# A transformer block on one core: VectorE's side work one piece per half key tile, the second rounding step on GpSimd, the weighted sum in the middle of the score products

**Profile.** How to read it: one execution, slowest core, us unless ns; L and a number is a source line. 1 busy time by engine, 2 the same in 40 slices (tenths; PEclk the granted TensorE clock), 3 DMA queues, 4 the chain that set the end, 5 groups by cost and what they waited for, 6 DMA issues and landing times.

```text
span 955.2 us, 13961 instructions
## 1 busy us (share of the span) xinstructions
PE 857.3 (90%) x4954; PEld 339.9 (36%) x4954; DVE 771.5 (81%) x1020; ACT 662.8 (69%) x1321; POOL 358.5 (38%) x389
## 2 busy tenths in 40 slices
PE   5599899999999998999899998999899999999743
PEld 3243233333334432343334433343333433443323
DVE  6598998798988789787988789787989789872354
ACT  6028687778677786778678786778678786878620
POOL 2002223143633347153533347153433345224644
PEclk9659999999899999999999999999999999999975
DMA  3901100220112000310112000310210000000000
GB/s 132 261 1 63 61 13 24 96 65 18 35 34 101 23 24 24 107 39 23 48 43 101 24 24 23 115 39 8 53 35 13 12 24 23 1 2 23 1 11 12
DMA packets 33229, 42.54 MB, mean 45 GB/s; under 512 B 3908, under 2 KB 18696, under 8 KB 33160
## 3 DMA queue, kind: packets, MB, share of 16 engines
q1 hardware_dynamic: 33160, 41.65, 15.0%
HBM read 22.24 MB, written 18.87 MB: 43 GB/s over the span
## 4 chain that ended last, share of the span: by engine, by line
PE 66%; DVE 18%; ACT 7%; issue 5%; POOL 3%; DMA 1%; SPq 0%; POOLq 0%; ACTq 0%; DVEq 0%
PE ring L494 26%; PE o_ps L401 21%; DVE nm L1123 10%; PE ring L401 10%; ACT prob L808 6%; PE ring L398 5%; PE mx L457 4%; DVE gc L1225 1%; DVE tg L1227 1%; ACT osb L659 1%; DMA kparts<-prob 1%; POOL th L961 1%; POOL uc L959 1%; DMA kop<-kparts 0%; DVE nmhl L1132 0%
## 5 line engine op out<-in xcount | busy, mean ns | idle before, releaser
L1123 DVE TENSOR_REDUCE nm<-mx 128x1 f32<-128x1024 f32 x512 | 612.6, 1214 | 114.6 <-PE mx L457 112.3
L808 ACT ACTIVATE prob<-ring 128x512 f32<-128x512 f32 x1024 | 547.3, 601 | 142.3 <-PE ring L494 141.1
L457 PE MATMUL mx<-kop,qop 62*128 62x512 f32 x1024 | 413.0, 476 | 33.0 <-DVE nm L1123 23.1
L494 PE MATMUL ring<-qop,kop 64*128 64x512 f32 x1024 | 404.9, 464 | 21.7 <-ACT prob L808 19.4
L494 PEld LDWEIGHTS ring<-qop,kop 64*128 64x128 f32 x1024 | 171.3, 188 | 325.0 <-ACT prob L808 249.5
L401 PE MATMUL o_ps<-prob,vst 128*9 128x512 f32 x2048 | 274.7, 609 | 0.0
L457 PEld LDWEIGHTS mx<-kop,qop 62*128 62x128 f32 x1024 | 172.3, 194 | 71.1 <-DVE nm L1123 58.6
L946 POOL TENSOR_TENSOR attn<-nsb,rden 128x128 f32<-128x128 f32 x32 | 13.4, 420 | 155.4 <-DVE rden L1138 155.4
L401 PEld LDWEIGHTS o_ps<-prob,vst 128*9 128x9 f32 x2048 | 30.4, 88 | 71.5 <-issue 37.3
L867 POOL TENSOR_TENSOR prs<-pve,negpow 128x4 f32<-128x4 f32 x6 | 6.1, 1017 | 98.9 <-DVE pve L1088 98.9
L860 POOL TENSOR_TENSOR parts<-raw,parts 128x512 f32<-128x512 f32 x12 | 15.3, 1274 | 70.9 <-DVE parts L1095 70.9
(11 more groups left out here) (163 smaller groups left out, 730.4 us busy)
## 6 DMA issues: line engine op xcount, KB each, us to landing
qop<-qparts SPq DMA_DIRECT2D x64, 128.0 KB, 3.9
kop<-kparts SPq DMA_DIRECT2D x32, 256.0 KB, 3.9
kparts<-parts SPq DMA_DIRECT2D x14, 512.0 KB, 3.7
qparts<-parts SPq DMA_DIRECT2D x14, 512.0 KB, 4.2
xin<-in_L_attn_x SPq DMA_DIRECT2D x8, 256.0 KB, 3.3
qop<-shift SPq DMA_DIRECT2D x128, 4.0 KB
xres<-in_L_attn_x SPq DMA_DIRECT2D x8, 256.0 KB, 2.9
out<-res SPq DMA_DIRECT2D x7, 256.0 KB, 3.9
```

The costliest lines, as they stand in the source:

```text
L457: last = nc.tensor.matmul(mxbank(("mx", u))[:, half * 512:(half + 1) * 512], qop[rows, 2 * g + v, q * P:(q + 1) * P].bitcast(F32R), kop[ro ...
L494: nc.tensor.matmul(free(("st", i, kt, idx))[:, :], kop[at:at + SROWS, 2 * g + r // 2, kt * P:(kt + 1) * P].bitcast(F32R), qop[at:at + SROW ...
L808: nc.scalar.activation(prob[:, kt % 2, ORDER[idx], :], ps[:, :], ACT.Exp, scale=SCALE).then_inc(s_emp, 1)
L1123: v.tensor_reduce(nm[:, j % 2, col:col + 1], mxbank(("mx", u))[:, :], AX_X, ALU.max, negate=True).then_inc(s_mxe, 1)
```

**Starting point.**

| | before |
|---|---|
| time, median of 3 (lowest to highest) | 955.92 us (955.76 to 958.38) |
| profiled execution | 956.87 us, its span 955.2 us |
| PE / DVE / ACT / POOL busy | 90% / 81% / 69% / 38% of the span |
| chain that ended last | PE 66%, DVE 18%, ACT 7%, issue 5%, POOL 3% |
| maxima `L1123` on DVE | 612.6 us, 512 of 1,214 ns |
| exponentials `L808` on ACT | 547.3 us, 1,024 of 601 ns |
| mean granted TensorE clock | 0.942 of full |

**Computes.**

```python
h = layernorm(x) * (1 + ca) + sa                  # sa..gb: six rows per batch from silu(c) @ wmod
q, k, v = heads(h @ Wq.T), heads(h @ Wk.T + bk), heads(h @ Wv.T)
attn = softmax(q @ k.T / sqrt(8), axis=-1) @ v    # 16 heads, 1024 x 1024 scores each
x = x + ga * (merge(attn) @ Wo.T + bo)            # ga, gb: magnitude at least 0.25
h = layernorm(x) * (1 + cb) + sb
def fq(x):                                        # blocks of 16 along the last dim
    scale = max(max(abs(xb)) / 6.0, 1e-12)
    return GRID[searchsorted(MID, abs(xb / scale))] * sign(xb) * scale   # 0 .5 1 1.5 2 3 4 6
g, u = fq(h) @ fq(w_gate).T, fq(h) @ fq(w_up).T
x = x + gb * (fq(silu(g) * u) @ fq(w_down).T)
```

**Change tried.** Four things change. VectorE's pieces get other places, so that at most one hangs behind each maximum: the layer-norm statistics of a coming chunk go from the fourth step of a chunk to the first step of the next one (in the first chunk to its third step), and those of the residual start at the end of the first step. The second half of the magic number (multiply and clamp) goes to GpSimd as a `tensor_scalar` for chunks 0 to 6; VectorE keeps the masking (`a_power`, `h_power`). TensorE does the weighted sum of the previous key tile after the second score product of a tile and not after the fourth, and most of its side pieces move from the first half of the tile to the second. Some of GpSimd's and SyncE's lists are put in another order to match, and at the end `final` comes behind the two powers of the last norm.

```diff
@@ -222,26 +222,26 @@
             if c + 2 < NCH:
-                places = ((0, 4, 0), (0, 6, 0), (0, 7, 0), (1, 0, 0)) if c == 0 else ((0, 0, 1), (0, 3, 0), (0, 5, 1), (0, 7, 0))
+                places = ((0, 4, 0), (0, 6, 0), (0, 7, 0), (1, 0, 0)) if c == 0 else ((0, 0, 1), (0, 1, 1), (0, 3, 1), (0, 7, 1))
                 if here in places:
...
             if c >= 1:
-                for key, when in (("T1", (0, 4, 1)), ("O", (0, 6, 0)), ("T2", (2, 0, 1))):
+                for key, when in (("T1", (0, 4, 1)), ("O", (0, 6, 1)), ("T2", (2, 1, 1))):
                     if here == when:
                         return (key, c - 1)
-                places = ((2, 3, 0), (2, 4, 0), (2, 6, 0), (3, 0, 0))
+                places = ((2, 2, 1), (2, 4, 1), (2, 6, 1), (3, 0, 1))
                 if here in places:
                     return ("gate", c - 1, places.index(here))
-                places = ((2, 2, 1), (2, 5, 1), (2, 7, 0), (3, 2, 1))
+                places = ((2, 3, 1), (2, 5, 1), (2, 7, 1), (3, 1, 1))
                 if here in places:
...
             if c >= 2:
-                places = ((1, 3, 0), (1, 4, 0), (1, 6, 0))
+                places = ((1, 3, 1), (1, 4, 1), (1, 6, 1))
                 if here in places:
                     return ("hT", c - 2, places.index(here))
-                if here == (1, 7, 0):
+                if here == (1, 7, 1):
                     return ("down", c - 2)
@@ -259,9 +259,8 @@
                         MN[("mx", 2 * (8 * i + kt + LEAD) + idx // 2)] = len(MN)
-                    if idx == 1 or idx == 3:
-                        if misc(i, kt, idx // 2):
-                            RN[misc(i, kt, idx // 2)] = len(RN)
+                    if idx % 2 == 1 and misc(i, kt, idx // 2):
+                        RN[misc(i, kt, idx // 2)] = len(RN)
         for key in ([("N", STEPS - 1), ("T1", LAST), ("O", LAST), ("hT", LAST - 1, 0), ("hT", LAST - 1, 1), ("hT", LAST - 1, 2),
@@ -372,13 +371,14 @@
                     sp.dma_start(ot_d[:, (c - 2) * QT:(c - 1) * QT, :], res[:, :, :]).then_inc(s_out, 16)
-                if g == 2 and c + 3 < NCH:
-
-                    if c == 0:
-                        sp.wait_ge(s_pxd, 2 * QT)
-                    else:
-                        sp.wait_ge(s_pxn, c)
-                    sp.dma_start(xin[:, (c + 3) % 2], xt_d[:, (c + 3) * QT:(c + 4) * QT, :]).then_inc(s_xin[(c + 3) % 2], 16)
+                if i == 1:
+
+                    sp.wait_ge(s_pxd, 2 * QT)
+                    sp.dma_start(xin[:, 1], xt_d[:, 3 * QT:4 * QT, :]).then_inc(s_xin[1], 16)
+                if g == 2 and c + 4 < NCH:
+
+                    sp.wait_ge(s_pxn, c + 1)
+                    sp.dma_start(xin[:, c % 2], xt_d[:, (c + 4) * QT:(c + 5) * QT, :]).then_inc(s_xin[c % 2], 16)
                 if i + 1 < STEPS:
@@ -612,14 +612,12 @@
                         if idx == 1:
-                            if misc(i, kt, 0):
-                                others(misc(i, kt, 0))
-                    if kt > 0:
-                        weighted(i, kt - 1)
-                    elif i > 0:
-                        weighted(i - 1, KT - 1)
-                    if misc(i, kt, 1):
-                        others(misc(i, kt, 1))
+                            if kt > 0:
+                                weighted(i, kt - 1)
+                            elif i > 0:
+                                weighted(i - 1, KT - 1)
+                        if idx % 2 == 1 and misc(i, kt, idx // 2):
+                            others(misc(i, kt, idx // 2))
@@ -799,13 +797,13 @@
                 for kt in range(KT):
-                    if kt == 1 and i > 0:
-                        o_out(i - 1)
                     for idx in range(NR):
...
                         nc.scalar.activation(prob[:, kt % 2, ORDER[idx], :], ps[:, :], ACT.Exp, scale=SCALE).then_inc(s_emp, 1)
+                        if kt == 0 and idx == NR - 1 and i > 0:
+                            o_out(i - 1)
                         if idx % 2 == 1 and misc(i, kt, idx // 2):
@@ -835,7 +833,7 @@
         def _(pool):
-            tt = nc.gpsimd.tensor_tensor
+            tt, ts = nc.gpsimd.tensor_tensor, nc.gpsimd.tensor_scalar
@@ -912,6 +910,8 @@
                    ALU.mult).then_inc(s_xq0, 1)
+                pool.wait_ge(s_aex, n)
+                ts(amg[:, :], aex[:, :], MAGIC, MAGIC, ALU.mult, ALU.max).then_inc(s_amg, 1)
                 pool.wait_ge(s_amg, n)
@@ -952,6 +952,11 @@
                    hinv[:, blocks(t)].unsqueeze(2).to_broadcast([P, FB, 16]), ALU.mult).then_inc(s_hq0, 1)
+
+            def h_step(t, n):
+                el = quarter(t)
+                pool.wait_ge(s_hex, n)
+                ts(hmg[:, el], hex_[:, el], MAGIC, MAGIC, ALU.mult, ALU.max).then_inc(s_hmg, 1)
@@ -995,6 +1000,8 @@
                     p_lower(c + 2, 0, 2 * c + 6)
+                if c >= 1 and c + 3 < NCH:
+                    p_norm(c + 3)
                 if c == 0:
@@ -1011,19 +1018,21 @@
                     normed(NG * c + 1)
-                    for t in range(3):
+                    for t in (0, 1):
                         gated(f, t, QT * f + t + 1)
...
                         h_scaled(t, 2 * f + 1)
-                    if c + 3 < NCH:
-                        p_norm(c + 3)
+                    gated(f, 2, QT * f + 3)
+                    h_step(0, QT * f + 1)
+                    h_rounded(0, QT * f + 1, QT * f + 1, RN[("hT", f - 1, FT - 1)] + 1 if f > 0 else 0)
+                    gated(f, 3, QT * f + 4)
                     normed(NG * c + 2)
-                    gated(f, 3, QT * f + 4)
-                    for t in (0, 1):
-                        h_rounded(t, QT * f + t + 1, QT * f + t + 1, RN[("hT", f - 1, FT - 1)] + 1 if f > 0 else 0)
+                    h_step(1, QT * f + 2)
+                    h_rounded(1, QT * f + 2, QT * f + 2, 0)
                     for t in (2, 3):
...
                     for t in (2, 3):
+                        h_step(t, QT * f + t + 1)
                         h_rounded(t, QT * f + t + 1, QT * f + t + 1, 0)
@@ -1032,11 +1041,11 @@
             normed(STEPS - 1)
-            final(LAST - 1)
             for h in range(2):
...
                 tt(ars[:, tiles], ave[:, tiles], negpow[:, tiles], ALU.pow).then_inc(s_ars, 1)
+            final(LAST - 1)
             pool.wait_ge(e_an, QT)
@@ -1201,9 +1210,12 @@
-            def a_magic(cols, ready, when, n):
+            def a_power(cols, ready, when, n):
                 dve.wait_ge(ready, when)
                 v.tensor_scalar(aex[:, cols].bitcast(U32), xqa[:, cols].bitcast(U32), EXPONENT, None, ALU.bitwise_and).then_inc(s_aex, 1)
+
+            def a_magic(cols, ready, when, n):
+                a_power(cols, ready, when, n)
                 dve.wait_ge(s_aex, n)
@@ -1219,10 +1231,14 @@
-            def h_magic(t, ready, when, n):
+            def h_power(t, ready, when, n):
                 el = quarter(t)
...
                 v.tensor_scalar(hex_[:, el].bitcast(U32), hqa[:, el].bitcast(U32), EXPONENT, None, ALU.bitwise_and).then_inc(s_hex, 1)
+
+            def h_magic(t, ready, when, n):
+                el = quarter(t)
+                h_power(t, ready, when, n)
                 dve.wait_ge(s_hex, n)
@@ -1233,7 +1249,7 @@
                     n_recip(i - 1)
-                if at == 1 and kt == 3 and i + 1 < STEPS:
+                if at == 0 and kt == 4 and i + 1 < STEPS:
                     m_split(i + 1)
@@ -1246,45 +1262,46 @@
                         tables(2 * (kt - 1) + at)
-                    if g == 1 and 4 <= kt < 6 and at == 0:
+                    if g == 1 and 4 <= kt < 6 and at == 1:
                         weights(kt - 4)
...
                 elif cc < NCH:
-                    if here == (0, 4, 1):
+                    if here == (0, 3, 1):
                         p_upper(cc, 1)
-                    if here == (0, 6, 1):
+                    if here == (0, 5, 0):
                         p_upper(cc, 0)
                 if cc + 1 < NCH:
-                    places = ((3, 0, 0), (3, 0, 1), (3, 1, 1), (3, 2, 0))
+                    places = ((2, 1, 0), (2, 2, 0), (2, 3, 1), (2, 5, 0)) if c == 0 else ((0, 0, 0), (0, 1, 0), (0, 1, 1), (0, 2, 0))
                     if here in places:
                         p_stats(cc + 1, places.index(here))
-                    if here == (3, 2, 1):
+                    if here == ((2, 6, 0) if c == 0 else (0, 2, 1)):
                         p_eps(cc + 1)
                 if c >= 1:
-                    if g == 1 and kt < 2:
-                        a_stats(f, 2 * kt + at)
-                    if here == (1, 2, 0):
+                    places = ((0, 7, 1), (1, 0, 0), (1, 0, 1), (1, 1, 0))
+                    if here in places:
+                        a_stats(f, places.index(here))
+                    if here == (1, 1, 1):
                         a_eps(slice(0, QT), QT * c)
...
                         a_max(slice(0, QT * P), slice(0, QT * XB), s_h2, c)
```

(14 more changed lines are left out.)

**Outcome.**

| | before | after |
|---|---|---|
| time, median of 4 | 956.50 us | 923.63 us |
| span of the profiled execution | 955.2 us | 922.0 us |
| VectorE busy | 771.5 us | 739.5 us |
| GpSimd busy | 358.5 us | 410.2 us |
| granted TensorE clock, second chunk to last step | 0.98 | 1.00 |

A forecast was written before the change was run, and what follows sets the result against it. VectorE was taken to bound each chunk's fourth step, TensorE nearly the others. 17 us from multiply-and-clamp plus 1 to 3 us of clock, put at 19, gave 955.9 - 19 = 937 us, between 919 and 954.

The forecast's parts named there:

- Where the limit lies: Steps of a chunk: the fourth is VectorE's, the others nearly TensorE's; relief of VectorE pays in the fourth alone.
- The multiply-and-clamp pieces, 17 us: Fourth step, chunks 1 to 6: four pieces leaving VectorE save 2.8 us in each chunk, 17 us.
- GpSimd elsewhere has room: 16.34 of 27 us busy: GpSimd outside the last step: busy 16.34 of 27 us, so it was said to have room.
- The statistics, "I count little": Chunks 1 to 4: four statistics of 0.28 us with aggregates leave the fourth step for a first step; little counted.
- The clock, 1 to 3 us: Where TensorE no longer loses clock: 1 to 3 us more gained in all.
- The weighted sum, taken as cancelling: Middle of a key tile: more even spacing of TensorE's long pieces cancels against needing the exponential just before it.
- The price that the prediction set against it: TensorE waits some 0.1 us for ScalarE in each of 256 key tiles, costing 25 us.
- any rival that the prediction named: Strongest slower end: earlier weighted sum makes TensorE wait, ending at 962 us; slower by over 0.3% had chance 0.13.
- The end, taken as cancelling: Kernel's end: powers no longer waiting behind a 1.26 us piece gain some 2 us; GpSimd's longer rounding takes it back.

**Why the prediction was right, and where it was not.**

**The main cause.** The kernel became 33 us faster (956.5 to 923.6 us) chiefly because the fourth step of each chunk was limited by VectorE, at a lowered TensorE clock, and with VectorE's and GpSimd's lists changed no longer is: 26.83 us became 23.53 us in the mean of seven chunks, 23.1 us in all. With everything changed except TensorE's and ScalarE's order the kernel took 931.9 us, 25 us less than before, and the fourth step 23.3 us; with TensorE's and ScalarE's order alone it took 955.3 us and that step stayed at 27.0 us. How much of this comes from VectorE's places and how much from the order of GpSimd's list, no run separates.

**Where the limit lies: right.** The prediction read VectorE's 26.14 busy us of 27 in the fourth step of chunk 3, beside TensorE's 24.45 and a granted clock of 0.94, as VectorE's limit. In the fourth steps of chunks 5 and 6 VectorE was busy about 24.2 of 26.7 us, so that the busy share alone does not show a limit there; the runs above do. The fourth step gave most of the gain, and after the change the same step has VectorE busy 22.0 of 23.6 us at a clock of 1.00.

**The multiply-and-clamp pieces, 17 us: right in sign, wrong in its condition.** With these pieces put back on VectorE and all else changed, the kernel took 937.3 us, so they are worth 13.7 us. That this is near 17 is in part luck. The prediction gave each fourth step the full 2.8 us of the four pieces (1.14, 0.98, 0.35 and 0.34 us in chunk 3, so the size is right); at full clock the step fell by only 1.0 us (24.65 to 23.65), and the rest lies in three fourth steps that had a lower clock and in first steps shorter by 0.5 us. And moved alone into the kernel before they made it slower, 973.0 us: the fourth step fell by over 2 us, but the next chunk's first step grew by 4, and the stretch behind the last exponential by 6.4. This is the step of the prediction that failed most: "GpSimd elsewhere has room: 16.34 of 27 us busy". A busy share says nothing on when an in-order list delivers. The operation takes 1,387 ns on GpSimd, two of them stood ahead of a scaling and made it late, and VectorE waited 3.08 us behind it with the maxima stopped. The changed kernel takes the offload well with a diff that also moves VectorE's pieces, brings the first rounding ahead of a gated piece and takes the norm of the coming chunk out of that step. For the norm this is shown (next paragraph); for the others it is argued from the list, and no run has them alone.

**The statistics, "I count little": mis-sized.** Before, the fourth step was 1.4 us longer in chunks 1 to 4, which have them, than in chunks 5 and 6. With statistics and GpSimd's norm put back in that step and all else changed, the time was 932.1 us, so the move is worth 8.4 us. The run moves both together, but its trace tells them apart: VectorE's four short pieces cost nothing there (the fourth step stayed at 23.5 us), and the 3.2 us of GpSimd work behind them delayed the same scaling, for which VectorE waited 1.5 us; the first steps of chunks 2 to 5 grew by 2.0 us, and by 3.3 us where the clock fell too.

**The clock, 1 to 3 us: mis-sized.** In that same kernel two first steps with the clock at 0.94 took 29.3 us and two with the same instructions at 1.00 took 28.1 us. A deficit of 0.06 over 29.3 us, 1.8 us, thus cost 1.2 us, two thirds of itself. In the kernel before, the clock was below full only in the fourth steps of chunks 1 to 6 (0.83 in the first, 0.94 in the others) between the second chunk and the last step, a deficit of some 13 us; the kernel after had 1.00 throughout. Two thirds of 13 make about 9 us, an estimate, and they are part of the 23.1 us of the fourth steps; where VectorE was the limit a slower TensorE may have cost less. The clock came back with the same lists of VectorE and GpSimd: with everything but TensorE's order changed it was 1.00 in all fourth steps, with TensorE's order alone it was 0.94 in that of chunk 3. The Trainium skill (TensorE: Matmul & The Clock Gate, Terms) puts the penalty of throttled time at that time multiplied by the share of pulses held back, which here is the whole 1.8 us. The trace shows a third less.

**The weighted sum, taken as cancelling: nearly right by itself, wrong in company.** TensorE's whole order alone moved the time by 1.6 us (ratio 0.9983, interval 0.9964 to 1.0003), which is not clear of noise. On top of the other changes it is worth 8.3 us (931.9 to 923.6). The price that the prediction set against it, 0.1 us of waiting for ScalarE in each key tile, did not come: ahead of the sum's matmuls TensorE stood idle 12.0 us in all after the change and 0.0 before, and 10.1 of these go to the copy of the finished output (`osb`), not to the exponentials. What matters in these runs is that the long side pieces and the sum stand in different halves of a key tile. With them back to back, no scores come for 1.8 us, ScalarE and VectorE stand idle for 1.1 and 1.2 us, and VectorE waited 10.0 us for scores in that third step against 6.6; with the sum alone put at the end the kernel took 949.8 us, and with the sum alone in the middle of the old order 997.5 us, worse than any rival that the prediction named.

**The end, taken as cancelling: off by 2 us.** The stretch behind the last exponential fell from 58.7 to 56.6 us. GpSimd's longer rounding did not take the gain back as forecast. It can: moved alone into the kernel before it made this stretch 65.1 us long. But in the trace after, it ended 0.9 us behind the last exponential, and one piece later GpSimd waited 1.1 us for VectorE's reciprocal, so the rounding no longer held up the end.

In sum: 19 us forecast, 33 measured. Of the excess, the statistics and GpSimd's norm with 8 us, the clock and TensorE's order on top of the rest with about as much each, overlap too much to be added, as the clock is part of both the others. In one order of building up they can be: TensorE's order 1.6 us (955.3), then the places, the statistics and GpSimd's order 18.0 us (937.3), then the step on GpSimd 13.7 us (923.6). In another order the terms would be others; moved first, the step on GpSimd is a loss of 16.6 us. How the 18.0 us divide between VectorE's places and the statistics was not taken apart further, nor was how much of it is clock.

**What to carry to other kernels.**

Before work goes to an engine with a low busy share, follow its list in order through the stretch where it gets the work, and find who waits for its last item: here the same move cost 16.6 us with the old places and lists and brought 13.7 us with the new ones. Place long pieces of one engine apart, where its consumers have only a few buffers: what counted was not where the weighted sum stood but that the long side pieces stood in the other half of the tile. And price a changed part in the company it will have; the step on GpSimd and the sum in the middle were losses alone, and TensorE's whole order was worth next to nothing.

**What the runs showed of the hardware that was not expected.**

GpSimd's `tensor_scalar` with two operations on 128 x 352 f32 took 1,387 ns, longer than its `tensor_tensor` of the same shape with two inputs (942 ns), and VectorE needs 0.35 us for it when GpSimd is idle. The Trainium skill (GPSIMD Engine Reference, 4.1 Engine selection) calls GpSimd's one-input operations roughly line-rate; this trace does not agree, with about four times VectorE's time.

VectorE's own short operations in SBUF stretch while GpSimd runs: in the kernel before, the same multiply-and-clamp took 0.98 us beside a GpSimd `tensor_tensor` and 0.35 us alone. The Trainium skill (GPSIMD Engine Reference, 1. Specifications) says that the two engines share their interfaces to SBUF, and the trace agrees. The maxima, which read PSUM, kept their 1,215 ns while GpSimd's busy time rose by 52 us.
